# A two-layer transformer kernel whose first-layer query and key work is issued one eighth of a pass earlier

## The diff under test

In the first layer, the queries and keys of pass n + 2 go from eighth 4 to eighth 3 (their transposed input from 3 to 2), the head sums and norms from 5 to 4, the rotation from 6 to 4 and 5, the scaling of both halves of the heads from eighth 7 and the following eighth 0 to eighth 6, and the low parts on GpSimd likewise. The third pair of feed-forward up-projections goes from eighth 3 to 4, and its `swiglu` from 3 to 5, ahead of the maxima. The transposition of the first eight maxima moves behind the down-projection in eighth 6. At the change of layers some weight splits, normalisations, a cast and the projections of passes 7, 8 and 15 are put elsewhere.

```diff
-        low_at = {..., (SEAM, 6): [8, 9], (SEAM, 7): [10], (NB, 0): [11]}
+        low_at = {..., (SEAM, 6): [8, 9], (NB, 0): [10], (NB, 2): [11]}
...
# TensorE
-                    if u == 3:
+                    if u == 3 and n < NB:
                         for m in first(b):
                             project_first(m)
...
+                        for m in first(f):                 # u == 2
+                            turned("xnT", m, xn, xn_ok)
...
+                    if (n, u) == (NB, 3):
+                        project_first(b)
                     if u == 3:
-                        for m in coming(n):
+                        for m in second(e):
                             if m != NB:
                                 turned("xnT", m, xn, xn_ok)
-                        for m in first(d):
-                            if n < NB:
-                                hidden(m, 4)
-                                hidden(m, 5)
-                    if u == 4 and n >= NB:
+                        for m in first(f):
+                            q_and_k(m, 0)
+                            q_and_k(m, 1)
+                    if u == 4:
                         for m in first(d):
                             hidden(m, 4)
                             hidden(m, 5)
...
                     if u == 6:
-                        for m in first(e):
-                            maxima_T(m, 0)
...
                             for m in first(d):
                                 down_first(m)
+                        for m in first(e):
+                            maxima_T(m, 0)
# GpSimd
-                    if u == 0:
-                        for m in first(e):
-                            low_heads(m, 1)
-                    if u == 7:
+                    if u == 6:
                         for m in first(f):
                             low_heads(m, 0)
+                            low_heads(m, 1)
...
# ScalarE: modulated (first layer) 3 -> 2, raw_heads 4 -> 3, gate(m, 2) 3 -> 4
-                            if v != DVE_CAST and (n != SEAM or v == 0):
+                            if (v != DVE_CAST or m == NB) and (n != SEAM or v == 0):
                                 unit_heads(m, v)
# VectorE
                     for m, w in unit_at(n, u + 1):
                         for m in second(m):
-                            if (n, u) != (SEAM, 7):
+                            if (n, u) != (SEAM, 7) and n != NB:
                                 normalise_weights(m, w)
...
+                    if n == NB:                            # behind unit_maxima
+                        for m, w in unit_at(n, u + 1):
+                            normalise_weights(m, w)
...
-                    if (n, u) == (NB, 1):
-                        normalise(b, 1)
+                    if n == NB and u < 2:
+                        normalise(b, u)
...
+                    if u == 5 and n < NB:
+                        for m in first(d):
+                            swiglu(m, 2)
                     for m, w in unit_at(n, u + 5):
                         for m in first(m):
                             if u % 2:
                                 maxima(m, w)
                                 maxima(m, w + 1)
                     if u == 0:
-                        for m in first(e):
-                            scale_heads(m, 1)
...
-                    if u == 5:
+                    if u == 4:
                         for m in first(f):
                             head_sums(m, 0)
                             head_sums(m, 1)
                             head_norms(m)
+                            sin_part(m, 0)
+                            rotate(m, 0)
+                    if u == 5:
+                        for m in first(f):
+                            sin_part(m, 1)
+                            rotate(m, 1)
                     if u == 6:
                         for m in first(f):
-                            sin_part(m, 0)
-                            rotate(m, 0)
-                            sin_part(m, 1)
-                            rotate(m, 1)
+                            scale_heads(m, 0)
+                            scale_heads(m, 1)
...
                     if u == 7:
...
                         for m in first(n):
-                            normalise(m, 0)
-                        for m in first(f):
-                            scale_heads(m, 0)
+                            if m < SEAM:
+                                normalise(m, 0)
```

More of the change, by code:

```diff
@@ L265, in build @@
         high_at = {(SEAM, 0): [0], (SEAM, 1): [1, 2], (SEAM, 2): [3], (SEAM, 3): [4], (SEAM, 4): [5, 6], (SEAM, 5): [7], (SEAM, 6): [8, 9], (SEAM, 7): [10], (NB, 0): [11]}
-        low_at = {(SEAM, 1): [0], (SEAM, 2): [1, 2], (SEAM, 3): [3, 4], (SEAM, 4): [5, 6], (SEAM, 5): [7], (SEAM, 6): [8, 9], (SEAM, 7): [10], (NB, 0): [11]}
+        low_at = {(SEAM, 1): [0], (SEAM, 2): [1, 2], (SEAM, 3): [3, 4], (SEAM, 4): [5, 6], (SEAM, 5): [7], (SEAM, 6): [8, 9], (NB, 0): [10], (NB, 2): [11]}
         def piece(w, i):
@@ L490, in project_last @@
             def project_last(n):
-                pe.wait_ge(o_ok.sem, o_ok.at(n, UNITS))
+                pe.wait_ge(o_ok.sem, o_ok.at(n, UNITS - 1))
                 for t in range(TT):
@@ L495, in project_last @@
                     for k in range(KO[1]):
+                        if (t, k) == (0, KO[1] - 1):
+                            pe.wait_ge(o_ok.sem, o_ok.at(n, UNITS))
                         ins = mm(bank[:, 0:D], osb[:, o_tile(n, k), t * P:(t + 1) * P], wo[1][:, k, :], start=(k == 0), stop=(k == KO[1] - 1))
@@ L631, in _ @@
                         for m in second(b):
-                            if m < LAST:
+                            if m == NB:
+                                if u == 2:
+                                    project_second(m, 0)
+                            elif m < LAST:
                                 project_second(m, u - 1)
@@ L635, in _ @@
                                 project_last(m)
+                    if u == 3 and b == NB:
+                        project_second(b, 1)
                     if u in (3, 4):
@@ L674, in _ @@
                     if u == 4:
-                        for m in first(f):
-                            q_and_k(m, 0)
-                            q_and_k(m, 1)
                         if n == -2:
@@ L846, in _ @@
                 for u in range(UNITS):
-                    if n >= NB:
+                    if n >= NB and (n < LAST or u < 4):
                         for m, w in unit_at(n, u + 2):
                             after_maxima(m, w)
-                    if u == 0:
-                        for m in first(e):
-                            low_heads(m, 1)
-                    if u == 7:
+                    if u == 6:
                         for m in first(f):
                             low_heads(m, 0)
+                            low_heads(m, 1)
                     if u == 0:
@@ L868, in _ @@
                                 add_projected(m)
+                        for m in first(f):
+                            cos_part(m, 0)
+                            cos_part(m, 1)
                         for m in first(b):
@@ L875, in _ @@
                             spread2(m)
-                        for m in first(f):
-                            cos_part(m, 0)
-                            cos_part(m, 1)
                     if u == 6:
@@ L1050, in _ @@
                     if u == 1:
+                        if n == SEAM:
+                            modulated(e, "xnT", h[:, e % 2, :, :], h_ok, 0)
                         for m in first(d):
@@ L1062, in _ @@
                             keep_values(m, 0)
+                        for m in first(f):
+                            modulated(m, "xnT", h[:, m % 2, :, :], h_ok, 0)
                     if u == 0:
@@ L1069, in _ @@
                         keep_values(n, 3)
-                    if u == 1 and n == SEAM:
-                        modulated(e, "xnT", h[:, e % 2, :, :], h_ok, 0)
                     if u == 5:
@@ L1089, in _ @@
                             raw_heads(m, 1)
+                    if u == 4:
+                        for m in first(d):
+                            gate(m, 2)
                     if u == 5:
@@ L1095, in _ @@
                     if u == 6:
+                        for m in first(b):
+                            modulated(m, "h2T", h2, h2_ok, 4)
                         for m in first(e):
                             keep_maxima(m, 0)
-                        for m in first(b):
-                            modulated(m, "h2T", h2, h2_ok, 4)
                         if n == SEAM:
@@ L1270, in unit_heads @@
                 high, low = unit_tiles(u)
-                if u == DVE_CAST:
+                if u == DVE_CAST and n > NB:
                     bank = filled(dve, "q1", n, u)
@@ L1441, in _ @@
                         for m in second(b):
-                            if m < LAST:
```

(28 more changed lines are left out.)

## The program it belongs to

```python
# layer 0
h = modulate(rmsnorm(x), sh_msa, sc_msa)
q, k, v = split(h @ qkv_w.T)                    # 16 heads of 16
q, k = rmsnorm(q, q_norm_w), rmsnorm(k, k_norm_w)
q, k = apply_rope3d(q, k, positions)
x = x + g_msa * (softmax(q @ k.T * 16**-0.5) @ v @ proj_w.T + proj_b)
h2 = modulate(rmsnorm(x), sh_mlp, sc_mlp)
x = x + g_mlp * (silu(h2 @ w1.T) * (h2 @ w3.T) @ w2.T)
# layer 1
h = modulate(layernorm(x), sh_msa, sc_msa)      # 16 heads of 64
x = x + g_msa * (attention(h, W_qkv) @ W_out + b_out)
x = x + g_mlp * (gelu(modulate(layernorm(x), sh_mlp, sc_mlp) @ W1 + b1) @ W2 + b2)
```

## Baseline

| | before |
|---|---|
| time, median of 3 runs | 891.89 us |
| profiled execution: its time, its span | 896.84 us, 895.1 us |
| PE (TensorE matmul) busy | 819.7 us, 92% of the span |
| DVE (VectorE) busy | 607.1 us, 68% |
| ACT (ScalarE) busy | 459.0 us, 51% |
| POOL (GpSimd) busy | 170.3 us, 19% |
| chain that ended last | PE 77%, DVE 15%, issue 3%, ACT 2% |

### Profiler output for the unedited kernel

One profiled execution on the slowest core, in us unless ns is written; L12 is line 12 of the kernel. 1 busy time (PEld: TensorE's weight loads), 2 busy tenths in 40 slices (PEclk: granted clock), 3 DMA queues, 4 the chain that ended last, 5 costly groups with the idle time before them and its releaser, 6 DMA issues.

```text
span 895.1 us, 17558 instructions
## 1 busy us (share of the span) xinstructions
PE 819.7 (92%) x6544; PEld 655.4 (73%) x6544; DVE 607.1 (68%) x1442; ACT 459.0 (51%) x1238; POOL 170.3 (19%) x171
## 2 busy tenths in 40 slices
PE   4748689999999999889999999999999999999998
PEld 1335556677777777777877888888888888888777
DVE  4675776959587856775667577757766676676645
ACT  2235355464544346556444655745647457457431
POOL 1211123222222210000100121211211212211131
PEclk9768699999999999999999999999999999999999
DMA  8340000000000000200000200001001000010011
GB/s 304 106 194 1 1 12 2 19 1 19 2 19 10 9 19 2 65 1 2 18 1 1 72 1 15 23 2 37 1 1 36 1 14 25 1 36 2 1 36 36
DMA packets 12562, 25.74 MB, mean 29 GB/s; under 512 B 2056, under 2 KB 7200, under 8 KB 11968
## 3 DMA queue, kind: packets, MB, share of 16 engines
q1 hardware_dynamic: 12480, 24.63, 8.2%
HBM read 22.46 MB, written 2.16 MB: 28 GB/s over the span
## 4 chain that ended last, share of the span: by engine, by line
PE 77%; DVE 15%; issue 3%; ACT 2%; SPq 1%; DMA 1%; POOL 0%; DVEq 0%; ACTq 0%
PE T L358 9%; PE V L465 7%; PE T L381 7%; PE T L370 6%; PE T L506 6%; PE R L486 5%; PE T L400 5%; PE T L538 4%; PE R L558 4%; PE T L337 4%; DVE nm L1241 3%; PE T L527 3%; PE T L346 3%; PE T L411 2%; PE T L395 2%
## 5 line engine op out<-in xcount | busy, mean ns | idle before, releaser
L993 ACT ACTIVATE pt<-T,negb 128x256 f32<-128x256 f32 x256 | 118.2, 477 | 24.4 <-DVE negb L1250 24.3
L358 PE MATMUL T<-hx,w_high 128*128 128x256 f32 x512 | 107.3, 292 | 0.0
L1005 ACT COPY osb<-V 128x256 f32<-128x256 f32 x64 | 24.2, 379 | 157.6 <-PE V L465 157.6
L1241 DVE TENSOR_REDUCE nm<-T 128x2 f32<-128x512 f32 x128 | 79.4, 683 | 37.8 <-PE T L411 37.5
L1247 DVE TENSOR_REDUCE negm<-T 128x2 f32<-128x512 f32 x128 | 82.3, 684 | 21.5 <-PE T L370 20.6
L983 ACT ACTIVATE pt<-T 128x512 f32<-128x512 f32 x128 | 66.1, 603 | 59.3 <-PE T L434 59.3
L1275 DVE TENSOR_TENSOR qk<-T,qk 128x512 fp32r<-128x512 f32 x64 | 44.2, 691 | 76.3 <-ACT qk L951 76.0
L506 PE MATMUL T<-h,ffn 128*128 128x256 f32 x384 | 89.9, 387 | 2.1 <-ACT h L909 1.7
L358 PEld LDWEIGHTS T<-hx,w_high 128*128 128x128 f32 x512 | 83.7, 190 | 0.3
L506 PEld LDWEIGHTS T<-h,ffn 128*128 128x128 f32 x384 | 72.2, 193 | 13.5 <-issue 2.6
L1259 DVE TENSOR_SCALAR pt<-pt,rinv 128x256 f32<-128x256 f32 x256 | 74.5, 354 | 2.3
(11 more groups left out here) (179 smaller groups left out, 1741.1 us busy)
## 6 DMA issues: line engine op xcount, KB each, us to landing
g<-gates SPq DMA_DIRECT2D x24, 256.0 KB, 3.2
w_raw<-in_W_qkv SPq DMA_DIRECT2D x1, 3072.0 KB, 9.7
X<-in_x SPq DMA_DIRECT2D x8, 256.0 KB, 10.4
out<-X SPq DMA_DIRECT2D x7, 256.0 KB, 2.3
w_raw<-in_adaT SPq DMA_DIRECT2D x2, 768.0 KB, 6.1
w_raw<-in_W_mod SPq DMA_DIRECT2D x2, 768.0 KB, 8.8
wo<-in_W_out SPq DMA_DIRECT2D x1, 1024.0 KB, 11.8
g<-gates SPq DMA_DIRECT2D x8, 128.0 KB, 2.9
```

The costliest lines, as they stand in the source:

```text
L358: ins = mm(bank[:, q * NTOK:(q + 1) * NTOK], w[:, k, c:c + P], hx[:, n % 2, x, k, :], start=(k + j == 0), stop=(k + j == FT + 1))
L993: ins = a.activation(weight(n, 2 * u + hh)[:, c], bank[:, c], ACT.Exp, bias=negb[:, u % 2, hh, t:t + 1], scale=SCALE[1], accum_out=rsum[:, ...
L1241: v.tensor_reduce(nm[:, u // 4, :, col], bank[:, :].rearrange("p (t k) -> p t k", t=TT), AX.X, ALU.max, negate=True).then_inc(max_ok.sem, 1)
```

## Timing with the edit

The edit saved 0.58% of the run time.

The changed kernel takes 886.70 us (median of five runs, 885.59 to 887.85), the kernel before 891.97 us beside it: a ratio of 0.9942, 95% interval 0.9928 to 0.9957. It is faster by 5.3 us; 18.9 us were forecast.

What follows compares the result with a forecast made beforehand. TensorE was taken as the bound in eight first-layer passes, waiting once a pass for VectorE. A 28 us ceiling less a third left some 18 us, plus 1 us at the change of layers: 873 us, range 862 to 888 us.

Steps and rivals of the forecast that it cites:

- The scaling of the heads stands ahead of the maxima of eighth 1: First-layer passes: scaling, about 4.2 us on VectorE, delays the four maxima; moved to eighth 6, TensorE's 2.2 us wait should go.
- That is worth about 4 us in each of seven or so passes, 28 us.: First layer: ceiling of the gain, from the 2.2 us wait and up to 1.8 us of lowered clock a pass.
- A third of the gain comes back as new short waits.: First layer: VectorE has as much to do and queries and keys follow their input more closely; some 18 us left.
- The clock behind the wait falls to 0.91 and comes back if the wait goes.: First-layer stretch after the wait: clock 0.91 against 1.00 before costs up to 1.8 us a pass; most should return.
- The changes at the change of layers cut both ways, 1 us.: Change of layers: its moves cut both ways, counted as 1 us gained.
- The strongest way to the other side: First layer: head sums in eighth 4 delay eighth 5's maxima and banks, 3 us in eight passes, about 897 us; slower: 0.12.

## Looking back

### Why the forecast missed: the wait moved, and the change of layers paid

The change made the kernel 5.3 us faster (886.7 us against 892.0 us), where 18.9 us were forecast. That 886.7 us still lies within the range of 862 to 888 us, at its upper end, is luck: the forecast was a gain of 18 us in the first layer and 1 us at the change of layers, and the runs showed a loss and a much larger gain. With only the first-layer moves the kernel took 899.6 us, 0.7% slower than before; with only the moves at the change of layers and the end it took 880.2 us, 1.4% faster. **The main cause of the gain is the change of layers, worth 12.3 us by itself: TensorE's waits at the second layer's scores (L370) from 355 to 500 us fell by 7 us there, and the granted clock no longer dropped to 0.91 in the stretches at 400 and at 460 us.** The gain is less than that because the first layer lost some 7 us: its wait of 2.2 us a pass did not go, it moved.

- *The scaling of the heads stands ahead of the maxima of eighth 1; taken away, the 2.2 us wait behind them goes.* Right. In the kernel before, TensorE resumed at 219.90 us after 2.22 us; in the changed one it goes from 177.21 through to 180.86 us and on without a gap.
- *That is worth about 4 us in each of seven or so passes, 28 us.* Too high. Of the nine waits at this line in the trace of the kernel before, only six have this place in the pass, the one at 219.90 us and these:

```profile
101.65 0.80 PE L429 MATMUL T<-nmT,sel 32*128 32x512 f32 x4 [2.20 <-DVE nm L1241]
139.85 0.50 PE L429 MATMUL T<-nmT,sel 32*128 32x512 f32 x4 [1.53 <-DVE nm L1241]
179.20 0.51 PE L429 MATMUL T<-nmT,sel 32*128 32x512 f32 x4 [2.13 <-DVE nm L1241]
260.53 0.50 PE L429 MATMUL T<-nmT,sel 32*128 32x512 f32 x4 [2.14 <-DVE nm L1241]
301.20 0.51 PE L429 MATMUL T<-nmT,sel 32*128 32x512 f32 x4 [2.15 <-DVE nm L1241]
```

  They sum to 12.4 us, and the granted clock is lowered (0.91 or 0.92) in the stretches of 20 us behind the last four: with up to 1.8 us for each, an estimate of some 20 us.
- *A third of the gain comes back as new short waits.* This is the step that failed. The wait came back whole, at one other place (8.8 us in four from 150 to 300 us, against 8.7 us with the first layer of before), and the layer lost time. Queries and keys that come one eighth earlier put head sums, norms and a rotation on VectorE ahead of the swiglu and the maxima of eighth 5. The scores were ready at 197.75 us, the maxima began at 200.38, and TensorE in eighth 6 waited 2.21 us. What it waits for are banks: of the four it claims there, two are given back by that swiglu and two by the first two maxima. With the swiglu put behind the maxima the wait grew to 3.46 us and the kernel took 896.7 us; with only the first rotation (1.2 us) moved behind both, the wait fell to 1.08 us and the kernel took 874.2 us. So a slot on VectorE is worth what it delays: not how full VectorE is in a stretch, but what stands between the scores and the bank that TensorE claims next.
- *The clock behind the wait falls to 0.91 and comes back if the wait goes.* Right as a mechanism, but the wait didn't go. In the changed kernel the clock fell in each of the steady first-layer passes, which take 40.8 to 40.9 us. With the first layer of before it stayed at 1.00 behind one of four waits of the same length; passes without a fall took 39.3 and 39.4 us, passes with one 40.6 and 40.7 us. Behind the wait of 1.08 us it didn't fall at all, and a pass took 38.2 us: of the 2.6 us, 1.1 are the wait, and the other 1.5 go with the clock. How the loss of 7 us divides is not shown. Most of it seems to go with the clock: with the first-layer moves alone the mean granted clock was 0.956 to 0.958 in all seven executions (898.7 to 900.7 us); of 22 executions of the kernel before, 19 had 0.965 or 0.967 (891.5 to 893.5 us) and three 0.956 or 0.958 (896.7 to 897.5 us). The start of the pipeline may also have become longer: the fourth transposition of heads starts at 141.0 us in the changed kernel and at 143.0 us with the first-layer moves alone, against 137.7 and 140.8 us in the two traces that have the first layer of before.
- *The changes at the change of layers cut both ways, 1 us.* Wrong by a factor of twelve: they were judged as a list of moves, and the two stretches at 400 and 460 us, where the clock was 0.91 and TensorE busy for only 18 us of 20, had no place in the sum. Put back one by one, the projection of pass 7 ahead of its eighth's other work cost 3.4 us (its bank is needed for the next scores: 2.08 us of wait, the clock at 0.91). The projection of pass 8 an eighth earlier cost 2.3 us (1.84 us of wait), the weight splits and a normalisation 1.8 us; these two are less sure, as their intervals overlap with that of the changed kernel. The order of weights and maxima and the cast cost 0.4 and 0.1 us, less than the spread of the runs. The end of the program became 1.4 us shorter in the traces. About 3 us of the 12 have no cause shown by a run.
- *The strongest way to the other side: VectorE, blocked by the head sums, holds up the maxima of eighth 5 and the banks, 897 us.* That is what the first layer did: 899.6 us by itself. It was named with its price and then given 12%, although the change itself puts some 4 us of small dependent operations (193.90 to 197.95 us in the trace), a rotation and a swiglu ahead of those maxima. The time forecast, 873 us, is about what the kernel takes (874.2 us) once the rotation is out of the way, but by another sum: of those 17.8 us, 12.3 are those of the change of layers.

The Trainium skill, "Perfetto Trace Analysis", section "Identifying Performance Opportunities", says that the same gap repeating on the engine that should be saturated can mean that there isn't enough buffer memory for the next tile. The trace agrees, with a refinement: the gap of 2.2 us in TensorE recurs once a pass, what ends it is a bank given back, and the order of work on the engine that gives it back moved it by more than a microsecond either way with the same six banks.

### What to carry to other kernels

Where banks rotate in the order of the program, write down for each claim which instruction gives that bank back, and keep everything else on that instruction's engine behind it; work taken away from one such point must not be parked ahead of the next one. Read the trace of every stretch in which the clock falls before a part of a change is valued at nothing, and run the halves of a change apart: here they were worth -12.3 and +7 us. Price a wait together with the clock behind it: taking 1.1 us off a wait gave 2.6 us a pass here, and the clock then stayed up.

### What the runs showed of the hardware

Waits of 2.2 us in TensorE were followed by a fall of the granted clock, to a mean of 0.91 over 20 us (the lower of its two levels, 1.2 instead of 2.4 GHz, for a part of them), in every steady first-layer pass of the changed kernel, and behind three of four such waits in the kernel with only the moves at the change of layers. None of the four waits of 1.08 us was followed by one. A wait of 1.85 us in the second layer of the kernel before was followed by one (from 460 to 480 us the clock is 0.91); the same wait, 1.84 us long with the projection of pass 8 put back into the changed kernel, was not (1.00).

A VectorE operation of 0.20 us took 1.18 us in the changed kernel's steady passes, and ends with a GpSimd operation; both move in the change:

```profile
193.75 1.27 POOL L835 TENSOR_TENSOR area<-area,cs 128x512 f32<-128x512 f32 x1 [0.44 <-issue]
```

VectorE's small operation on the head sums (128x64) starts at 193.90 us and ends at 195.08; GpSimd's product, which began before it, ends at 195.02. In the kernel before, the same operation takes 0.20 us at 201.09 us, when GpSimd is idle. The Trainium skill, "SBUF — State Buffer", section "Who interferes with whom", has the two engines contend for a shared pair of ports, where the loser waits for the whole of the other's instruction; the trace agrees at this place. That microsecond lies ahead of the maxima too, so it should be a part of the 2.2 us; that is not shown, as no run took it away alone.
